# New turns of the engines, new PSUM banks and new filler places in a four-layer stack on eight cores

**Profile.** How to read it: one execution, slowest core, us unless ns; L and a number is a source line. 1 busy time by engine, 2 the same in 40 slices (tenths; PEclk the granted TensorE clock), 3 DMA queues, 4 the chain that set the end, 5 groups by cost and what they waited for, 6 DMA issues and landing times.

```text
span 239.6 us, 5749 instructions; the slowest of 8 cores (231.2 to 239.6 us)
## 1 busy us (share of the span) xinstructions
PE 198.8 (83%) x2159; PEld 141.2 (59%) x2159; DVE 184.8 (77%) x564; ACT 129.4 (54%) x278; POOL 87.2 (36%) x161
## 2 busy tenths in 40 slices
PE   8499569898757698989769999788776899899994
PEld 6186457754435588854548899555544657565343
DVE  1675435869999577499977787999998997984873
ACT  2034046325665455785547355337687787785274
POOL 2269201545778401639777021421132210011200
PEclk9769959889999999999999999999997999999999
DMA  4408993000057000000210002600036400000001
GB/s 121 138 5 238 281 367 75 3 0 1 7 76 226 7 3 0 0 3 0 55 36 3 4 1 70 199 3 1 3 88 166 101 0 4 3 3 0 0 3 44
DMA packets 18602, 13.99 MB, mean 58 GB/s; under 512 B 12228, under 2 KB 16011, under 8 KB 18447
## 3 DMA queue, kind: packets, MB, share of 16 engines
q1 hardware_dynamic: 17871, 13.40, 20.6%
q10 hardware_dynamic: 704, 0.24, 0.5%
HBM read 12.18 MB, written 0.27 MB: 52 GB/s over the span
## 4 chain that ended last, share of the span: by engine, by line
PE 49%; DVE 32%; issue 8%; ACT 6%; DMA 2%; ACTq 1%; DVEq 0%
PE ps_all L1515 7%; PE ps_all L1852 5%; PE ps_all L1495 5%; PE ps_all L1659 4%; DVE wide_b L1245 4%; DVE den L1231 4%; PE ps_all L1641 3%; DVE mx L1177 3%; DVE den L1235 3%; PE ps_all L1564 3%; PE ps_all L1507 2%; PE ps_all L1803 2%; DMA first_bias<-in_bias 2%; DVE wide_b L1180 2%; PE ps_all L1668 2%
## 5 line engine op out<-in xcount | busy, mean ns | idle before, releaser
L612 POOL TENSOR_TENSOR rstd<-rstd,minus_half 128x1 f32<-128x1 f32 x40 | 22.3, 558 | 70.8 <-DVE rstd L1155 70.3
L1495 PE MATMUL ps_all<-still 128*128 128x256 bf16 x199 | 34.2, 300 | 3.8 <-POOL still L615 1.1
L1495 PEld LDWEIGHTS ps_all<-still 128*128 128x128 bf16 x199 | 20.7, 108 | 16.1 <-issue 4.7
L1177 DVE TENSOR_REDUCE mx<-ps_all 128x8 f32<-128x512 f32 (+1 forms) x24 | 20.6, 864 | 6.1 <-PE ps_all L1552 3.1
L612 POOL TENSOR_TENSOR wide_a<-wide_a,wide_b 128x512 f32<-128x512 f32 x16 | 22.3, 1413 | 8.2 <-DVE wide_b L1245 8.2
L859 ACT COPY wide_a<-ps_all 128x512 f32<-128x512 f32 (+1 forms) x24 | 17.0, 726 | 12.7 <-PE ps_all L1515 10.8
L1515 PE MATMUL ps_all<-ident,wide_b 128*128 128x128 f32 x128 | 19.2, 284 | 1.8 <-ACT wide_b L875 1.4
L875 ACT ACTIVATE wide_b<-wide_b 128x512 f32<-128x512 f32 (+1 forms) x20 | 14.3, 716 | 8.7 <-DVE wide_b L1180 8.6
L1591 PE MATMUL ps_all<-w_qkv,qt 128*128 128x512 f32 x32 | 15.8, 617 | 2.5 <-ACT qt L883 1.9
L859 ACT COPY wide_c<-ps_all 128x128 f32<-128x128 f32 (+2 forms) x24 | 11.7, 495 | 10.9 <-PE ps_all L1515 6.9
L1515 PEld LDWEIGHTS ps_all<-ident,wide_b 128*128 128x128 f32 x128 | 14.3, 144 | 3.7 <-DVE wide_b L1180 1.1
(11 more groups left out here) (247 smaller groups left out, 511.0 us busy)
## 6 DMA issues: line engine op xcount, KB each, us to landing
w_qkv<-in_w_qkv SPq DMA_DIRECT2D x2, 768.0 KB, 9.4
w<-in_w SPq DMA_DIRECT2D x3, 384.0 KB, 9.4
raw<-in_tern SPq DMA_DIRECT2D x1, 1024.0 KB, 12.4
wide_c<-wide_c SPq DMA_DIRECT2D x16, 64.0 KB, 2.1
wide_a<-in_k SPq DMA_DIRECT2D x4, 256.0 KB, 2.7
wide_a<-in_k SPq DMA_DIRECT2D x8, 128.0 KB, 3.1
v_pad<-in_v SPq DMA_DIRECT2D x8, 128.0 KB, 3.4
conv_rep<-in_conv_w SPq DMA_DIRECT2D x1, 768.0 KB, 6.4
```

The source lines that it names most:

```text
L612: return gp.tensor_tensor(o, a, b, op)
L1177: v.tensor_reduce(most, of, AX.X, ALU.max).then_inc(*done(f"{n}_max"))
L1495: mm(ps_all[:, bank, 0:STILL], still[:, 0:P], still[:], start=True, stop=True)
```

**Old kernel.**

- time, median of 2 runs: 241.8 us (241.47 to 242.13)
- profiled execution's own time: 241.33 us
- its span, slowest core (core 3): 239.6 us
- spans of the eight cores: 231.2 to 239.6 us
- mean granted TensorE clock of the cores: 0.950 to 0.971
- busy on core 3: PE, DVE, ACT, POOL: 198.8, 184.8, 129.4, 87.2 us
- chain that ended last: PE, DVE, issue, ACT: 49%, 32%, 8%, 6% of the span
- filler matmuls (L1495): 199, 34.2 us busy

**Task.**

```python
x = x + jnp.tanh(g_xattn[0]) * _L0_xattn_ref(ctx_2048, _layernorm(x, axis=-1), mask_BxS2_fk1, mask_BxS2_fk1, L0_xattn_W_src, ...)
x = x + jnp.tanh(g_ffn[0]) * _L0_ffn_ref(_layernorm(x, axis=-1), L0_ffn_wqkv, ...)       # two layers: 8 heads, window 64, GEGLU
x = x + jnp.tanh(g_xattn[1]) * _L1_xattn_ref(_layernorm(x, axis=-1), ctx_2048, mask_BxS2_if0, ...)  # lengths: cumsum, search, depool
x = x + jnp.tanh(g_ffn[1]) * _L1_ffn_ref(_layernorm(x, axis=-1), ...)                     # top 2 of 8 experts
x = x + jnp.tanh(g_xattn[2]) * _L2_xattn_ref(ctx_2048, _layernorm(x, axis=-1), mask_BxS2_ik0, L2_xattn_b)
x = x + jnp.tanh(g_ffn[2]) * _L2_ffn_ref(_layernorm(x, axis=-1), ...)                     # ternary weights, 8-bit tokens, GELU
x = x + jnp.tanh(g_xattn[3]) * _L3_xattn_ref(_layernorm(x, axis=-1), ctx_2048, ...)       # 16 heads
x = x + jnp.tanh(g_ffn[3]) * _L3_ffn_ref(_layernorm(x, axis=-1), ...)                     # ternary, depthwise conv of 3, SiLU
return x
```

**Patch.** Four tables of constants are replaced; no function is edited and no instruction that computes the result is added or dropped. The strings of turns differ in many single places, the banks of nearly all products differ, and the filler table lists other stages, with counts that sum to 262 in place of 199. The list of banks is cut here to its first lines and its last ones.

```diff
--- before.py
+++ after.py
@@ -127,141 +127,144 @@
 
 ORDER = {
     "pe": """
-        0.112223103103201.2103.2113..03223031011222330301102231312021031310230203210120320101321230213002303
-        3211021031231021031032031023203021320132001120231201233112302031122030312120330113301021233010121102
-        031301103210213020231020123023023230203123132323310201323
+        0.111232031320201.210312.132..2033013011222033310012231312021031310203201320102203101231230201302303
+        3211201013231021031032031023203021230132001120231021233112320301122030312123030113301021233010121002
+        131031102310231200320201132023022332032013132323310201323
         """,
     "act": """
-        ..011220331C21020..A..133230112112321302.233031C.002B013122031300230D11202103.123B211100322200AD3301
-        3321012302103302301021323012.01213021203132103212030113130102120330230121132010031111031202230300201
-        2223023233003213102321303213120323
+        .11202330.1210C2A0.1...3233011.21121320332203C103.00B213122031300D230.11202103123B21011032D220030333
+        21101230210A3302310021323012.01213210230132103212030113130102120330230121120310301111032102302300202
+        1230223230332031102312330213210323
         """,
     "dve": """
-        .22230032111.130.0213023110130022..11.3322.111...130320221..2.03303023.13.10102221333200031122033112
-        2001331110012.22220003010333312201031123221000233301132200113322100111331000020322233323010001020111
-        2212232010101012223233031210213101212102023023031311122212030302303131303220333301131212111121130320
-        2010201020201200101333233133303231310100123120232302003010112103132320323032001213222320301330001001
-        000020211111112223222232022003333303333311211222213333301023
+        .2212130310120..03123110323012200..11.3322.111...120232301..2.33003203.1301.102221333200031122031132
+        2001111331002.22230200010331323201013122213000233301123210013322100111331000020232233233010002011101
+        2212232010101012223230313121312112021202023030313101122232103032030310133220330331113121112121123130
+        2002201020001001112323332303303331310101023120232303002010113210103232323023002311223223010111330000
+        000010220121111222233222220003333330333311112202233331132023
         """,
     "pool": """
-        2ACC10..3B210A3.DDCB1.2.3.0112213332000.CA1203DBB11122003332.A0.D10230120123312031220311003.230123
+        21CB0A.3C12DA0B3..DC1.2.3.011221330203.0A120C3DBB111220002333..DA1023012012331203121031002.3230123
         """,
     "sp": """
-        .1.......2....03312..0...0132120310230123
+        .1....2.......301..2..3.01230031210320123
         """,
 }
 
 
 
 BANK_TABLE = """
-masks 6666 1 mask_rep
-cum 7777 1 search
-plugs 0000 1 plug
-means 1111 1 centred
-ternary_all 6666 1 steps
-l0a_kv 1740 1 l0a_k
-l0a_yt 6052 1 l0a_ht
-l0a_q 2157 1 l0a_qs
-l0a_sc 2404 2 l0a_sub
-l0a_pt 1450 1 l0a_pts
-l0a_pv 2220 2 l0a_o
-l0a_ot 5476 1 l0a_ots
-l0a_out 6654 1 l0a_x
-l0f0_yt 6237 1 l0f0_hs
-l0f0_qk 4042 2 l0f0_turned
-l0f0_v 0667 1 l0f0_vs
+masks 5555 1 mask_rep
+cum 1111 1 search
+plugs 2222 1 plug
+means 3333 1 centred
+ternary_all 7777 1 steps
+l0a_kv 2364 1 l0a_k
+l0a_yt 0031 1 l0a_ht
+l0a_q 5142 1 l0a_qs
+l0a_sc 1646 2 l0a_sub
+l0a_pt 0362 1 l0a_pts
+l0a_pv 2315 2 l0a_o
+l0a_ot 6045 1 l0a_ots
+l0a_out 6547 1 l0a_x
+l0f0_yt 0211 1 l0f0_hs
+l0f0_qk 4242 2 l0f0_turned
+l0f0_v 2677 1 l0f0_vs
 l0f0_qkt 4000 2 l0f0_qts
 l0f0_sc 2622 2 l0f0_sub
-l0f0_pt 4615 1 l0f0_pts
-l0f0_pv 2606 2 l0f0_o
-l0f0_ot 4607 1 l0f0_ots
-l0f0_wo 4161 1 l0f0_y1
...
...
 l3a0_sc 6264 2 l3a0_sub
 l3a1_sc 2426 2 l3a1_sub
-l3a0_pt 6264 2 l3a0_pts
-l3a0_pv 2020 1 l3a0_os
+l3a0_pt 6263 2 l3a0_pts
+l3a0_pv 3321 1 l3a0_os
 l3a1_pt 0402 2 l3a1_pts
-l3a1_pv 0507 1 l3a1_os
-l3a_tt 0340 1 l3a_o
-l3a_ot 4144 1 l3a_ots
-l3a_out 2333 1 l3a_x
-l3f_qt 1457 1 l3f_qts
-l3f_hid 6250 1 l3f_act
-l3g_qt 1304 1 l3g_qts
-l3g_out 2675 1 l3f_x
+l3a1_pv 7402 1 l3a1_os
+l3a_tt 0260 1 l3a_o
+l3a_ot 5114 1 l3a_ots
+l3a_out 2362 1 l3a_x
+l3f_qt 4716 1 l3f_qts
+l3f_hid 5341 1 l3f_act
+l3g_qt 6345 1 l3g_qts
+l3g_out 7221 1 l3f_x
 """
 
 
 
 WARM_TABLE = """
-l0a_kv 20 1 0 5
-l0a_yt 0 0 0 6
-l0a_q 0 4 0 0
-l0a_pt 9 24 2 0
-l0a_pv 0 1 1 0
-l0a_out 4 2 0 0
-l0f0_yt 0 0 4 5
-l0f0_qk 0 0 2 0
-l0f0_v 0 0 1 7
-l0f0_qkt 0 0 2 0
-l0f0_out 0 0 0 3
-l0f1_v 1 0 4 1
-l0f1_qkt 0 1 2 0
-l0f1_sc 1 10 0 0
-l0f1_pv 0 1 0 0
+l0a_kv 13 0 7 0
+l0a_yt 12 2 0 0
+l0a_sc 0 2 1 0
+l0a_pt 0 20 1 0
+l0a_pv 0 0 10 0
+l0a_ot 2 0 0 0
+l0a_out 0 0 7 0
+l0f0_yt 0 0 7 1
+l0f0_v 5 0 8 6
+l0f0_qkt 0 4 3 0
+l0f0_sc 0 0 9 0
+l0f0_lt 0 0 3 0
+l0f1_v 0 15 0 0
+l0f1_sc 0 11 0 0
+l0f1_pt 1 0 6 0
 l0f1_wo 0 0 0 1
-l0f1_sh 0 0 0 2
-l1a_out 0 0 0 3
-l1f_yt 0 0 0 3
-l1f_ot 0 0 0 2
+l0f1_sh 0 3 0 0
+l1a_yt 1 0 0 4
+l1a_out 5 0 0 2
+l1f_out 0 1 0 0
+l2a_yt 0 0 0 2
+l2a_sc 1 3 4 0
 l2a_pt 0 0 0 9
-l2f_qt 2 0 3 0
-l2f_hid 0 0 6 0
-l2g_qt 0 0 4 0
-l3a_yt 0 0 0 2
-l3a_qkv 10 0 2 0
-l3a1_sc 2 0 3 0
-l3a0_pv 0 0 0 1
-l3a1_pv 6 0 0 0
-l3a_tt 1 0 0 0
-l3a_ot 0 1 1 0
-l3a_out 0 0 0 1
+l2a_pv 0 0 1 1
+l2f_qt 0 0 3 0
+l2f_hid 0 0 9 0
+l2g_qt 0 0 0 5
+l2g_out 0 0 3 5
+l3a_yt 0 3 0 0
+l3a1_sc 0 0 4 0
+l3a0_pv 0 0 3 0
+l3a1_pv 1 0 2 0
+l3a_tt 0 8 0 0
+l3a_ot 0 6 4 0
+l3a_out 1 0 0 0
 l3f_hid 0 0 0 2
-l3g_qt 4 0 0 0
-l3g_out 3 0 1 0
+l3g_qt 5 0 3 0
+l3g_out 0 1 0 0
 """
 STILL = 256
 
```

More of the change, by code:

```diff
@@ L173 @@
+l0a_yt 0031 1 l0a_ht
[8 more added lines that the diff above has]
+l0f0_v 2677 1 l0f0_vs
 l0f0_qkt 4000 2 l0f0_qts
 l0f0_sc 2622 2 l0f0_sub
-l0f0_pt 4615 1 l0f0_pts
-l0f0_pv 2606 2 l0f0_o
-l0f0_ot 4607 1 l0f0_ots
-l0f0_wo 4161 1 l0f0_y1
[L179 to L211, removed]
+l0f0_pt 0405 1 l0f0_pts
+l0f0_pv 0605 2 l0f0_o
+l0f0_ot 1773 1 l0f0_ots
+l0f0_wo 2726 1 l0f0_y1
+l0f0_sh 1432 1 l0f0_y
+l0f0_lt 4530 1 l0f0_lts
+l0f0_hid 4463 2 l0f0_gated
+l0f0_out 0370 1 l0f0_x
+l0f1_yt 3374 1 l0f1_hs
+l0f1_qk 2166 2 l0f1_turned
+l0f1_v 0463 1 l0f1_vs
+l0f1_qkt 3246 2 l0f1_qts
+l0f1_sc 3052 2 l0f1_sub
+l0f1_pt 1053 1 l0f1_pts
+l0f1_pv 1066 2 l0f1_o
@@ new lines @@
+l0f1_ot 1043 1 l0f1_ots
+l0f1_wo 2043 1 l0f1_y1
+l0f1_sh 5562 1 l0f1_y
+l0f1_lt 7051 1 l0f1_lts
+l0f1_hid 0631 2 l0f1_gated
+l0f1_out 2575 1 l0f1_x
+l1a_yt 0021 1 l1a_ht
+l1a_out 3477 1 l1a_x
+l1f_yt 0172 1 l1f_ht
+l1f_lg 0461 1 l1f_o
+l1f_ot 5432 1 l1f_ots
+l1f_out 0145 1 l1f_x
+l2a_yt 5224 1 l2a_ht
+l2a_sc 0536 2 l2a_sub
+l2a_pt 1624 1 l2a_pts
+l2a_pv 4705 1 l2a_o
+l2f_qt 4533 1 l2f_qts
+l2f_hid 7374 1 l2f_pre
+l2g_qt 7647 1 l2g_qts
+l2g_out 1260 1 l2g_x
+l3a_yt 5401 1 l3a_ht
+l3a_qkv 0604 2 l3a_part l3a_vs
```

**After the run.** Slower: a run takes 1.3% more time than it did.

The changed kernel takes 244.72 us (median of 11 runs, 243.08 to 245.88) against 241.16 us of the kernel before (10 runs, 239.96 to 243.45). The ratio is 1.0129 with a 95% interval of 1.0084 to 1.0175: slower by about 3.1 us, within 2% (the medians lie 3.6 us apart). Ratios compare the fast executions alone, because in some executions the cores of one die show a lower clock and the time is longer, while the medians given for the experiments take in all executions. In the rounds of the experiments the kernel before had medians of 241.50 and 241.54 us, and each ratio is to that. The profiled execution took 244.5 us and has a span of 242.8 us on its slowest core, core 0; before it was 239.6 us on core 3.

A forecast was written before the change was run, and what follows sets the result against it. The bound was taken to change by stretch: full transfer engines (27 to 32.2 us), VectorE (51 to 75), TensorE (209 to 234). Sum: 241.8 + 0.3 (lengths) + 3.4 (fillers) - 2 (clock) - 3 (waits) = 240.5 us, range 235.5 to 246.

The forecast's parts named there:

- the credit of 3 us for new orders and banks: Outside the stretches bound by one engine or the lengths, new orders and banks shorten small waits, 3 us in all.
- No table alters a duration of a computing instruction: Whole kernel: the replaced tables leave the duration of every computing instruction as it was; no size given.
- The bound by the full engine: TensorE busy 23.96 of 25.00 us from 209 to 234 us: another order can win at most about 1 us.
- The fillers' share of the chain: 63 new fillers are 10.8 us of TensorE; at the old 4.5% share of the chain they add 3.4 us.
- The credit of 2 us for a higher clock: From 32.2 to 51 us, fillers ahead may raise the 0.80 clock; full clock saves some 3 us, 2 credited.
- the 5 us of credits: The two gains subtracted in the sum: 2 us for a higher clock and 3 us for shorter small waits.
- The stall on the lengths stays: From 27 to 32.2 us: VectorE's wait of 5.02 us for the late list of lengths remains.
- 0.3 us forecast: Kernel start: SyncE's earlier copy of tile 2's values can delay the lengths by up to 1.5 us; 0.3 us charged.

**Why the prediction was wrong.**

The prediction was 240.5 us, a small gain, in a range of 235.5 to 246 us; measured were 244.72 us, slower by 1.29% (interval 0.84% to 1.75%). The time lies in the range and within 2%, but on the other side, and its main cause is not among the prediction's terms. The step that failed is the credit of 3 us for new orders and banks, which were taken only to shorten waits: in layer 3 the new turns, banks and filler places together cost 4.3 us.

**The main cause.** I call the time from the start of the first score product of layer 3 (queries by keys) to that of its last convolution the stretch. It grew from 44.6 to 48.9 us, and with layer 3 and the end of layer 2 put back it was 44.6 us again and the kernel took 240.18 us. Of the 4.3 us, two pairs of score products that no longer follow each other directly cost 1.4 us, shown by joining them (48.9 to 47.5 us) and, in the kernel before, by splitting them (44.6 to 46.0 us). The order of the last turns costs 0.9 us, shown by putting it back. The other 2.0 us are split less surely. With both edits in place and layer 3's fillers dropped the stretch was 45.1 us, 1.5 us under what the two edits alone add up to. But this leaves 13 fillers in the stretch, where the kernel before had 32, so 1.5 us is not the fillers' part of the difference. In the chain of waits the fillers of the stretch take 1.5 us before and 2.7 us after, 1.2 us more. That their places matter and not only their number is seen with layer 3 put back: there the stretch held five fillers more than before and was no longer. What the other turns and banks cost, 0.5 us or more, stays open. Ahead of layer 3 the change gains 1.1 us on the slowest cores.

**"No table alters a duration of a computing instruction": what was built on this failed.** Of a single instruction it holds: a matmul of the score products takes at least 587 ns in both kernels. But the prediction went on from it as if the order of the turns moved only waits. A score product of one head half is eight matmuls on 32 rows each and takes 1.09 us alone. Two of them took 1.11 us together where nothing stood between. The program places the halves on partitions 0 to 63 and 64 to 127. The Trainium skill, "TensorEngine Tiling (Array Packing)", section "Key Properties", says that different tiles of the array can run matmuls in parallel; this case's trace agrees, with sixteen in 1.11 us. No run put two halves of the same rows next to each other, so that the different rows are the reason is argued and not shown. One filler of 128 rows between the halves was enough to end the overlap. So a list of turns does change how long TensorE is busy with the same work: moving two fillers made it 2.0 us more.

**The bound by the full engine was read one way only.** TensorE was busy 23.96 of 25.00 us from 209 to 234 us, and the prediction took this as "at most the rest to win", about 1 us. As a bound on a gain that holds. It says nothing on a loss. In the stretch TensorE was busy 43.03 of 45.20 us, counted to the end of the last convolution, and there 3.4 us were added to it (two split pairs 2.1, twelve fillers 1.3). Not all of that comes out at the end: of the 2.0 us of the split pairs 1.4 us did.

**The fillers' share of the chain was forecast rightly, their cost is not shown.** The prediction put 3.4 us of the new fillers on the path, and the chain's share of them grew by 3.5 us. A share of the chain is not yet a cost: ahead of layer 3, where most of this growth lies, the kernel became faster. In the stretch the chain holds 1.2 us more of fillers. There the table has hardly more of them for layer 3 (43 against 40, some of them outside the stretch), but 13 fillers of layer 2's last products now fall into it, and eight stand ahead of one transpose.

**The credit of 2 us for a higher clock was too large.** On the slowest cores the clock of the part behind the lengths (32.2 to 51.0 us before) rose only from 0.80 to 0.82, and that part shortened from 18.8 to 18.5 us: 0.3 us. The other cores show more. From the use of the lengths to the first product of layer 0's feed-forward part the eight cores took 15.9 us on average before, at a clock of 1.00 on three of them and of 0.79 to 0.90 on five, and 14.8 us after, at 1.00 on six. In four more executions with the new tables ahead of layer 3 it was 14.8 to 15.1 us, in one more with the old tables 16.2 us. So the clock did rise where the prediction put it, but for 1.0 us on average and hardly on the core that set the time; that the new fillers raised it was not tried.

**"New orders and banks shorten small waits, 3 us in all": a credit without a row.** All gains ahead of layer 3 together, those of the clock among them, came to 1.1 us on the slowest cores, and with layer 3 put back the kernel was 0.4% faster than before (interval 0.03% to 0.83%), about 1 us. In layer 3 the new order of the last turns made waits longer by 0.9 us. With 1.1 us in place of the 5 us of credits the sum would have been 241.8 + 0.3 + 3.4 - 1.1 = 244.4 us, close to the measured time by luck, as the split pairs are in none of these terms.

**The stall on the lengths stays: right.** On the slowest cores VectorE waited 5.02 us before and 4.76 us after, though SyncE asked for the lengths 1.5 us later (19.94 and 21.47 us). The full 1.5 us was not paid: there the lengths were used at 31.79 and 32.36 us, 0.6 us later for 0.3 us forecast, and over all eight cores at 29.7 and 29.9 us on average.

**What to carry to other kernels.**

In a row of the timeline, read the count beside the length: if sixteen small matmuls take what eight take, their order is worth as much as their number, and anything put between them, a filler too, can cost a whole product, here 1.0 us of TensorE. Before crediting a new order with shorter waits, look in the fullest stretch for such adjacencies in the old one and check whether the new list keeps them. A filler is free only where TensorE would have waited at least as long: count those ahead of a stage that someone waits for. Here 31 fillers, about 3 us of TensorE, were worth about 1.5 us of the stretch. And look at the clock on every core, not only on the slowest one.

**What was not expected of the hardware.**

The cores of one execution part at the start, before the lengths have landed. Before the change SyncE asked for them at 15.3 to 17.1 us on cores 1, 2, 5 and 6, and they were used at 26.3 to 27.3 us; on the other four it asked at 19.9 to 20.3 us, and they were used at 31.8 to 33.1 us. The clock in the next part adds to this: from there to the first product of layer 0's feed-forward part it took 14.2 us at a clock of 1.00 (cores 1 and 7) and 17.4 us at 0.80 (core 2). That product started from 40.9 to 49.9 us. From that product to the end the cores stay within 3 us of each other, 186.8 to 189.0 us to the last update of x. After the change the lengths are used from 26.9 to 32.4 us and the rest takes 189.8 to 192.7 us. So when a core is done depends much on its first 50 us, while a stretch in the middle repeats to 0.2 us on cores at a clock of 1.00: causes of 1 us were read from the stretch, not from the time. That the scatter of the slowest core from run to run comes from there too is likely and not shown.
